# Moving the normalisations of the first two LayerNorms from VectorE to ScalarE in a one-core macaron transformer block

**Trace summary.** How to read it: one execution, slowest core, us unless ns; L and a number is a source line. 1 busy time by engine, 2 the same in 40 slices (tenths; PEclk the granted TensorE clock), 3 DMA queues, 4 the chain that set the end, 5 groups by cost and what they waited for, 6 DMA issues and landing times.

```text
span 254.2 us, 5703 instructions
## 1 busy us (share of the span) xinstructions
PE 215.1 (85%) x1602; PEld 111.3 (44%) x1602; DVE 203.7 (80%) x779; ACT 143.4 (56%) x255; POOL 106.7 (42%) x204
## 2 busy tenths in 40 slices
PE   0799995968588988888988898898889788999994
PEld 0666864644213332332523333433333333459664
DVE  5799999898999699789588989898897876737811
ACT  2174461614457587576566767676775668680540
POOL 3452481917355574355053344235333464903000
PEclk9999999999955698897779979997997979999999
DMA  6624002658332025024012022012100005200411
GB/s 202 188 99 165 3 0 78 221 175 286 113 126 62 6 63 178 16 84 159 10 62 64 2 64 63 7 59 62 52 14 0 6 3 168 85 0 3 165 41 41
DMA packets 21054, 20.31 MB, mean 80 GB/s; under 512 B 2086, under 2 KB 19884, under 8 KB 21036
## 3 DMA queue, kind: packets, MB, share of 16 engines
q1 hardware_dynamic: 20208, 19.57, 24.5%
q10 hardware_dynamic: 828, 0.53, 0.7%
HBM read 12.52 MB, written 7.37 MB: 78 GB/s over the span
## 4 chain that ended last, share of the span: by engine, by line
PE 59%; DVE 18%; issue 10%; POOL 5%; ACT 3%; DMA 2%; DVEq 0%; SPq 0%; POOLq 0%; ACTq 0%
PE PS L907 18%; DVE PS L1135 11%; PE PS L843 9%; PE PS L797 8%; PE PS L779 8%; PE PS L873 6%; DVE nmax L1135 5%; ACT PT L689 2%; DMA x_sb<-in_L_attn_x 2%; PE PS L767 2%; PE PS L932 2%; PE PS L893 2%; POOL rstd L502 1%; POOL x_sb L507 1%; POOL x_sb L511 1%
## 5 line engine op out<-in xcount | busy, mean ns | idle before, releaser
L1135 DVE CUSTOM_DVE_ANT_0 PS<-PS,causal 128x512 f32<-128x512 f32 (+3 forms) x256 | 116.9, 526 | 20.0 <-PE PS L843 19.9
L689 ACT ACTIVATE PT<-PS 128x512 f32<-128x512 f32 x160 | 85.5, 602 | 34.7 <-PE PS L873 34.0
L577 POOL TENSOR_SCALAR_AFFINE_SELECT PT<-PT 128x512 f32<-128x512 f32 x64 | 40.1, 642 | 71.3 <-ACT PT L689 71.2
L843 PE MATMUL PS<-kb,qb 48*128 48x512 bf16 (+3 forms) x256 | 49.7, 335 | 15.4 <-DVE nmax L1135 13.3
L873 PE MATMUL PS<-qb,kb 51*128 51x512 bf16 (+3 forms) x256 | 48.2, 332 | 6.9 <-ACT PT L689 6.6
L907 PE MATMUL PS<-PT,v_st 128*32 128x128 f32 (+3 forms) x512 | 49.1, 504 | 0.0
L1135 DVE DVE_READ_ACCUMULATOR2_ANT nmax<- 128x1 f32 x256 | 36.4, 142 | 0.0
L843 PEld LDWEIGHTS PS<-kb,qb 48*128 48x128 bf16 x256 | 12.9, 96 | 42.8 <-DVE nmax L1135 33.0
L797 PEld LDWEIGHTS PS<-w2e,hT 128*128 128x128 f32 x256 | 29.9, 192 | 2.6 <-issue 1.9
L797 PE MATMUL PS<-w2e,hT 128*128 128x128 f32 x256 | 30.6, 275 | 0.0
L779 PE MATMUL PS<-xT,w1e 128*128 128x512 f32 x64 | 29.3, 601 | 0.0
(11 more groups left out here) (82 smaller groups left out, 205.7 us busy)
## 6 DMA issues: line engine op xcount, KB each, us to landing
even_bc<-even_rows SPq DMA_DIRECT2D x8, 512.0 KB, 3.6
qb<-q_rows SPq DMA_DIRECT2D x32, 96.0 KB, 2.3
kb<-k_rows SPq DMA_DIRECT2D x32, 96.0 KB, 2.4
q_rows<-qp SPq DMA_DIRECT2D x4, 384.0 KB, 2.8
k_rows<-kp SPq DMA_DIRECT2D x4, 384.0 KB, 2.9
x_sb<-in_L_attn_x SPq DMA_DIRECT2D x4, 256.0 KB, 5.6
q_rows<-qp SPq DMA_DIRECT2D x4, 256.0 KB, 3.1
k_rows<-kp SPq DMA_DIRECT2D x4, 256.0 KB, 3.2
```

Of the source, the lines that this page charges most:

```text
L577: pool.affine_select(out=part, in_=part, compare_op=ALU.is_ge, fill=0.0, base=0, pattern=[[0, 4], [1, P]], channel_multiplier=-1).then_inc ...
L689: act.activation(PT[:, j % 2, c * 512:(c + 1) * 512], e_bank(j, c), ACT.Exp).then_inc(exp_done, 1)
L843: return pe.matmul(dst, rows_of(qb, hh, j, ROWS)[:, i * P:w], rows_of(kb, hh, j, ROWS)[:, 0:w])
L1135: return dve.tensor_tensor_reduce(out=src, in0=src, in1=causal[:, T - src.shape[1]:T], scale=-1.0, scalar=-NEG, op0=ALU.add, op1=ALU.min, ...
```

**Starting point.**

| what | before |
|---|---|
| median of 3 runs | 257.76 us (256.06 to 261.01) |
| profiled execution | 255.93 us, span 254.2 us |
| mean granted TensorE clock | 0.912 |
| busy: PE / DVE / ACT / POOL | 215.1 / 203.7 / 143.4 / 106.7 us |
| chain that ended last, by engine | PE 59%, DVE 18%, issue 10%, POOL 5%, ACT 3% |
| xn in the first 75 us, VectorE (L1044) | 32 instructions, 17.6 us busy, 642 ns each |
| xn in the whole run, VectorE (L1044) | 48 instructions, 551 ns each |
| rstd on GpSimd (L502) | 12 instructions, 1030 ns each |
| copy 128x512 from PSUM on ScalarE / copy 128x6 | 0.60 us / 0.17 us |
| four transposes of xn on TensorE, at 12.77 us / at 27.17 us | 1.06 us / 0.60 us |

**Task.**

```python
def _layernorm(x, axis=-1, eps=1e-05):
    m = jnp.mean(x, axis=axis, keepdims=True)
    v = jnp.var(x, axis=axis, keepdims=True)
    return (x - m) / jnp.sqrt(v + eps)

x = x + 0.5 * ffn(_layernorm(x), W1, b1, W2, b2, scale)     # LayerNorm kind 0
x = x + attention(_layernorm(x), w_attn, b_attn, w_proj, b_proj)   # kind 1
x = x + 0.5 * ffn(_layernorm(x), W1, b1, W2, b2, scale)     # kind 2

# ffn: up-projection, exact GELU, down-projection. m1 and m2 are outer products of 16 of the
# normalised rows, so the weights are made anew for each batch:
h = jnp.einsum('bsd,hd->bsh', x, W1) + scale * jnp.einsum('bsd,bhd->bsh', x, m1) + b1
h = jax.nn.gelu(h, approximate=False)
out = jnp.einsum('bsh,oh->bso', h, W2) + scale * jnp.einsum('bsh,boh->bso', h, m2) + b2
# attention: causal softmax(q k^T / sqrt(8)) v in float32, then the projection
```

**Patch.** The normalised tiles of kinds 0 and 1 are made on ScalarE as x times rstd plus shift, where shift is minus the mean times rstd and is made on GpSimd, with one operation ahead of the power and one behind it. `rstd_of` is shared, so kind 2 has the two operations too, while its tiles stay on VectorE. On ScalarE the first batches' tiles stand among the first copies and, for batches 2 and 3, ahead of the first GELU; the tiles of kind 1 stand behind the next batch's GELU.

```diff
             def rstd_of(n):
+                pool.wait_ge(ln_aggr, n + 1)
+                need(pool, ln_done, n - 1)
+                pool.tensor_scalar(less_mean[:, n % 2, :], mv[:, n % 2, :, 0], -1.0, None, ALU.mult).then_inc(ln_pow, 1)
                 pool.wait_ge(ln_var, n + 1)
-
-                need(pool, ln_done, n - 1)
-                pool.tensor_tensor(rstd[:, n % 2, :], var_eps[:, n % 2, :], mhalf[:, :], ALU.pow).then_inc(ln_rstd, 1)
+                pool.tensor_tensor(rstd[:, n % 2, :], var_eps[:, n % 2, :], mhalf[:, :], ALU.pow).then_inc(ln_pow, 1)
+                pool.wait_ge(ln_pow, 2 * (n + 1))
+                pool.tensor_tensor(shift[:, n % 2, :], less_mean[:, n % 2, :], rstd[:, n % 2, :], ALU.mult
+                                   ).then_inc(ln_rstd, 1)
...
+            def normalised(kind, b, src):       # on ScalarE
+
+                n = ln(kind, b)
+                act.wait_ge(ln_rstd, n + 1)
+                need(act, t_done, n + 1 - B)
+                if kind == 1:
+                    act.wait_ge(even_out, 16 * (b + 1))
+                for i in range(NT):
+                    last = act.activation(xn[:, b, i, :], src[:, b * NT + i, :], ACT.Identity,
+                                          bias=shift[:, n % 2, i:i + 1], scale=rstd[:, n % 2, i:i + 1])
+                    if i == 0:
+                        last.then_inc(ln_head, 1)
+                last.then_inc(ln_done, 1)
...
+            normalised(0, 0, x_sb)
             transposed_weight(0, w1T, w1_ps)
+            normalised(0, 1, x_sb)
             x_for_ffn(0, 0)
             transposed_weight(1, w2T, w2_ps)
             x_for_ffn(0, 1)
             transposed_weight(2, b_cols, b_ps)
+            normalised(0, 2, x_sb)
+            normalised(0, 3, x_sb)
 
             act.wait_ge(wT_ok, 3)
             for s in range(B + 1):
                 if s < B:
                     gelu(s)
+                if s >= 1:
+                    normalised(1, s - 1, x1_sb)
                 if s + 2 < B:
                     x_for_ffn(0, s + 2)
...
                 last.then_inc(ln_stats, 1)
                 dve.wait_ge(ln_stats, n + 1)
+                need(dve, ln_rstd, n - 1)
...
             x_statistics(1)
-            normalised(0, 0, x_sb)
-            normalised(0, 1, x_sb)
...
             down_weights(0, 0)
-            normalised(0, 2, x_sb)
             x_statistics(3)
             up_weights(0, 1)
-            normalised(0, 3, x_sb)
             down_weights(0, 1)
...
                     v_rows(s - 2)
-                normalised(1, s, x1_sb)
                 if s + 2 < B:
                     down_weights(0, s + 2)
```

More of the change, by code:

```diff
@@ L101, in macaron_program @@
         rstd = sb("rstd", [P, 2, NT])
+        less_mean = sb("less_mean", [P, 2, NT])
+        shift = sb("shift", [P, 2, NT])
         xn = sb("xn", [P, B, NT, C])
@@ L168, in macaron_program @@
         ln_var = sem("ln_var")
+        ln_pow = sem("ln_pow")
         ln_rstd = sem("ln_rstd")
```

**Predicted.** TensorE was taken to bound the front stage up to about 58 us, then VectorE's row maxima the attention. The terms +5.0 - 3.7 + 0.7 + 0.3 gave +2.3 us: 260.0 us, with 256.0 to 264.0 holding it 8 times in 10.

**Outcome.** Slower: a run takes 3.4% more time than it did.

| what | before | changed |
|---|---|---|
| median | 258.29 us (256.06 to 261.01, 4 runs) | 266.96 us (263.48 to 267.34, 4 runs) |
| ratio to before | | 1.0335, 95% interval 1.0207 to 1.0463 |
| profiled execution, span | 255.93 us, 254.2 us | 267.34 us, 265.6 us |
| mean granted TensorE clock | 0.912 | 0.877 |
| busy: PE / DVE / ACT / POOL | 215.1 / 203.7 / 143.4 / 106.7 us | 220.8 / 192.1 / 155.7 / 112.9 us |

The change made the kernel slower by 3.4%. VectorE has 11.6 us less to do and TensorE, with the same instructions, 5.7 us more. The two profiled executions lie 11.4 us apart, the medians 8.7 us.

The account below looks back on a forecast made before the run.

Parts of the forecast that it names:

- the clock behind the idle time: TensorE, idle for 5 us, returns at its starting pace; batch 0's down-projection and batch 1's up-projection take some 4 us more.
- what VectorE's lighter load gives back: Before 58 us, the 2.6 us v rows' wait and most of the 1.2 us k rows' wait go: 3.7 us.
- The late GELU: On ScalarE, the first GELU starts at about 22.2 us instead of 16.91; TensorE idles, everything after shifts about 5 us.
- the wait for GpSimd: Batch 3's tiles need a power that GpSimd makes only behind its bias addition, from 18.68 to 19.72 us.
- The last batch's tiles: At the front's end, they wait behind the evacuation of q and k on ScalarE, about 0.7 us more.
- The shift in the last LayerNorm: In the last LayerNorm, the shift adds 0.3 us.
- VectorE's row maxima: After about 58 us they pace the attention, which the change leaves alone.

**Why the prediction was wrong.**

**The main cause.** The tiles of batches 2 and 3 of the first LayerNorm stand ahead of the first GELU in ScalarE's program order, and those of batch 3 wait for GpSimd's chain, so the GELU comes 6.0 us late (22.94 instead of 16.91 us). TensorE stands idle for 6.65 us and comes back at a granted clock of 0.50. With the first GELU put ahead of those tiles, and nothing else changed, the ratio to the kernel before fell from 1.029 (1.0216 to 1.0364) to 1.0065 (1.0011 to 1.0118). With those eight tiles alone moved to ScalarE, of the 32 that the change moves, TensorE stood idle for 6.51 us and the kernel took 266.06 us (260.46 to 266.99) beside 255.36 us (253.19 to 259.81).

The prediction had this mechanism, and the sum around it was too small: +2.3 us and 260.0 us, with 264.0 us as the upper bound, where 266.96 us was measured. It held the outcome to be within 2%, with a chance of 0.74; the ratio was 1.0335. Two steps failed: the clock behind the idle time, which the sum left out (4.3 us), and what VectorE's lighter load gives back (3.7 us forecast, 0.9 measured). The late GELU was mis-sized by 1.1 us. Its terms follow, against the two profiled executions, which are 11.4 us apart (the medians are 8.7 us apart). The lag is how much later the changed kernel does the same thing.

- *The late GELU shifts everything by about 5 us.* The second up-projection came 8.7 us later (30.66 against 21.95 us). 6.1 us of that is the late GELU, as the run with TensorE's idle time filled by needless products shows (28.04 us at a full clock). The step was a little small, since four tiles took 1.65 us on ScalarE (477 to 506 ns each, each record overlapping the next) and had been set at 0.28 us each. The row that the wait for GpSimd was read from shows GpSimd idle for 0.29 us until VectorE's variance was there, so the bias addition was not what held the power. The Trainium skill, page "ScalarE: Activation LUTs", section "What ACT_TABLE_LOAD costs", gives 186 ns plus 0.833 ns for each element, and some 93 ns more for each operand that is a pointer, as scale and bias both are here; for 128 elements that is an estimate of 479 ns, and the trace agrees (477 to 506 ns).
- *The clock as a mere way to another end.* The prediction named it, put it at 4 us, and left it out of the sum. It belonged in the sum: the granted clock was 0.91 from 17 to 20 us, 0.50 from 20 to 27 us and 1.00 from 30.6 to 58 us, with TensorE idle from 17.03 to 23.68 us, and it cost the other 2.6 us of the 8.7 in that stage. The Trainium skill's page "TensorE: Matmul & The Clock Gate", section "What's actually happening", has the same two levels, 1.2 GHz for an idle and 2.4 GHz for a busy array; the trace agrees (0.50 and 1.00). With the clock kept up, the kernel was no faster as a whole (1.0386, interval 1.0304 to 1.0468), but it was not timed on one chip with the changed kernel, so this term is shown for the stage and not for the end.
- *3.7 us come back through the v rows and the k rows.* This step failed outright. The v rows' wait went from 2.56 to 1.18 us, so 1.4 us came back; the k rows' wait grew from 1.2 to 1.8 us. VectorE was rid of 4.33 us of tiles in that stretch, but 1.07 us of it went to the down-projection's weights, w2e (3.53 instead of 2.46 us), 0.84 to a cast (1.27 instead of 0.43) and 0.96 to the last part of q (1.65 instead of 0.69): the tiles had been slow beside GpSimd (4.33 us, against 1.11 us for four of the last batch, which ran while GpSimd was idle), and what takes their place beside GpSimd is slow in turn. The Trainium skill's "GPSIMD Engine Reference", section "Specifications", says that GpSimd shares its SBUF interfaces with VectorE and that VectorE instructions with two SBUF inputs, or in a 2-port performance mode, contend with it; w2e and the last part of q, both with two tensor inputs in SBUF, agree, while the four instructions that make the up-projection's weights from two such inputs took 1.14 us beside GpSimd's power, against 1.13 us for the first set, which read PSUM and ran while GpSimd was idle. That the sharing stretches them is the reading of these durations, and no run took GpSimd's work away. The two refunds were also no sum of two: both waits hang on the same VectorE work, whose end has a lag of 7.3 us (49.39 against 42.07 us), 1.4 us less than the 8.7. TensorE, freed of 1.4 us of the first wait, reached the second sooner by as much, and the way from the last part of q to the k rows took 0.5 us more (10.57 instead of 10.04 us).
- *The last batch's tiles, +0.7 us.* Right in kind: they waited on ScalarE behind the evacuation of q and k, TensorE waited 1.44 us for them, and its lag grew by 1.0 us there, from 9.4 us at the transposes of batch 2 to 10.4 us at the last maxima of the first four heads.
- *The shift in the last LayerNorm, +0.3 us.* It cost nothing that shows: the lag is 11.4 us when GpSimd begins its part of that LayerNorm (222.23 against 210.87 us), 11.4 us at the first GELU of the second feed-forward (232.87 against 221.49 us) and 11.4 us at the end.
- *Left out:* a second fall of the clock. After the k rows' wait of 1.77 us a down-projection's quarter and the v product of batch 1 took 1.97 and 1.91 us instead of 1.16 and 1.06, 1.7 us in all. The granted clock was 0.50 from 61 to 63 us. The kernel before, after its 1.2 us wait, kept a clock of 1.00 from 52 to 66 us. With only the tiles of the second LayerNorm on ScalarE the same 16 instructions took 3.81 us behind a wait of 1.76 us; with the first GELU put ahead and a wait of 1.62 us they took 2.22 us, so the fall came in one and not in the other, with waits 0.14 us apart; what decides it stays open.

The terms as measured (second up-projection, v rows, k rows, second fall of the clock, last tiles): 8.7 - 1.4 + 0.5 + 1.7 + 1.0 = 10.5 us at 75 us; the lag read there is 10.4 us (75.34 against 64.92). The remaining 0.9 to 1.0 us of 11.4 arose during the attention and was not traced to an event. The prediction held VectorE's row maxima to pace the attention, but the chain that ended last in the kernel before runs for 59% of its span through TensorE and for 18% through VectorE. TensorE's granted clock at the start of the attention was lower in the changed kernel, 0.56 and 0.58 from 76 to 88 and 88 to 100 us, against 0.64 and 0.65 from 66 to 78 and 78 to 90 us before; whether that is the cause stays open.

With the order put right the rest of the change still costs 0.65% (1.0065, interval 1.0011 to 1.0118). With only the tiles of the second LayerNorm on ScalarE the runs were too few and too wide to give a price (252.64 to 260.7 us beside 253.19 to 259.81).

**What to carry to other kernels.**

An instruction moved to an idle engine must be judged by what stands behind it in that engine's program order: eight small tiles, 3.3 us of work, held a GELU for 6 us, since they waited for a chain that the GELU did not need. An instruction that is slow beside another engine is not a saving of its full duration, because its successor may take over the slowness; of 4.33 us removed, 1.46 us were left, and 1.4 us reached TensorE. And an idle time of TensorE in a full stage should be priced with the slower products behind it.

**What the runs showed of the hardware.**

The granted clock fell to 0.50 within an idle time of 6.65 us, and after work came back the first 16 instructions of the down-projection took 3.79 us against 2.05 us with the idle time filled. It also dropped behind a much shorter idle time, the wait for the k rows: to 0.50 in the changed kernel from 61 to 63 us, behind 1.77 us in one execution and 1.97 us in another, and with the tiles of the second LayerNorm alone on ScalarE from 52 to 54 us, behind 1.76 us. In the same place it stayed at 1.00 behind 1.23 us in the kernel before, and behind 1.62 and 1.50 us in the two executions profiled with the GELU first (from 50 to 60 us). The idle time was not varied on purpose, so no limit is read from this.

Beside GpSimd's operations on 128x512 float32, several of VectorE's instructions took 2.4 to 3.9 times as long as in places where GpSimd was idle or at smaller work: four tiles 4.33 us instead of 1.11, w2e (the down-projection's weights) 3.53 instead of 1.50, a cast 1.27 instead of 0.43, the last part of q 1.65 instead of 0.69. The first part of q was not slower there (0.67 us), but GpSimd's product beside it took 1.70 us instead of 1.16.
